# Expert tiles of a mixture-of-experts layer: gathered rows turned by a transposing DMA instead of TensorE and ScalarE, with deeper rings

## The diff under test

The gathered rows are no longer turned by TensorE and copied by ScalarE. SyncE issues one transposing DMA per tile, from `g_in` to `xg`, which becomes a ring of four. The two PSUM banks of the turned rows go to up and gate, which now have four banks; `act_hi`, `act_lo` and `act_t` become rings of three. TensorE turns the activation two rounds behind up and gate (one before) and makes the down product three rounds behind (two before); ScalarE's and VectorE's orders follow. The gather ring has nine places, and gathers run eight ahead. One int32 of padding shifts the buffers behind `home`.

```diff
--- before.py
+++ after.py
@@ -58,8 +58,10 @@
 HROW = 2 * D + 2 * NE
 YROWS = TOKENS * TOP_K + 1 + TILES * P
 GROUP_AT = (TOKENS * 2 + 1, TOKENS * 3 + 1, TOKENS, 0)
-GBUF = 8
-AHEAD = 7
+GBUF = 9
+AHEAD = 8
+XBUF = 4
+DEEP = 3
 YBUF = 4
 
 IN_PLACE = (4, 5, 6)
@@ -319,13 +321,13 @@
         owner = c6([TILES - NE, NE], F32)
         n_beyond = c6([TILES - NE], F32)
         wrap = c6([TILES - NE], F32)
-        home = c6([TILES - NE], I32)
+        home = c6([TILES - NE + 1], I32)[:, 0:TILES - NE]
         g_in = c6([GBUF, HROW], F16)
-        xg = c6([2, 2 * KB, P], F16)
+        xg = c6([XBUF, 2 * KB, P], F16)
         sg = c6([2, D], F32)
-        act_hi = c6([2, D], F16)
-        act_lo = c6([2, D], F16)
-        act_t = c6([2, 2 * KB, P], F16)
+        act_hi = c6([DEEP, D], F16)
+        act_lo = c6([DEEP, D], F16)
+        act_t = c6([DEEP, 2 * KB, P], F16)
         y = c6([YBUF, D], F32)
         y_gate = c6([TILES], F32)
         picked = c6([NE], F32)
@@ -457,8 +459,7 @@
         home_ready = sem("home_ready")
         trash_made = sem("trash_made")
         rows_in = [sem(f"rows_in{i}") for i in range(GBUF)]
-        xg_turned = sem("xg_turned")
-        xg_ready = sem("xg_ready")
+        xg_moved = [sem(f"xg_moved{i}") for i in range(XBUF)]
         m_hidden = sem("m_hidden")
         m_silu = sem("m_silu")
         m_act = sem("m_act")
@@ -642,6 +643,12 @@
                 expert_home(e)
             sp.wait_ge(h_rows, 3)
             sp.dma_start(h_store.rearrange("(t p) c -> p t c", p=P), hrow.bitcast(F32)).then_inc(h_stored, 16)
+            for i in range(TILES):
+                sp.wait_ge(rows_in[i % GBUF], 16 * (i // GBUF + 1))
+                if i >= XBUF:
+                    sp.wait_ge(m_hidden, i - XBUF + 1)
+                sp.dma_start_transpose(xg[:, i % XBUF, :, :], g_in[:, i % GBUF, 0:2 * D])\
+                    .then_inc(xg_moved[i % XBUF], 16)
             for i in range(YBUF):
                 sp.wait_ge(y_sent[i], 16 * len(range(i, TILES, YBUF)))
             for b in range(B):
@@ -1052,35 +1059,33 @@
             act.wait_ge(logits_shifted, 1)
             nc.scalar.activation(expw, expw, ACT.Exp).then_inc(logits_exp, 1)
 
-            def turned_in(i):
-                act.wait_ge(xg_turned, i + 1)
-                if i >= 2:
-                    act.wait_ge(m_hidden, i - 1)
-                nc.scalar.activation(xg[:, i % 2, :, :].rearrange("p k q -> p (k q)"), ps_h[:, i % 2, 0:2 * KB * P],
-                                     ACT.Copy).then_inc(xg_ready, 1)
-
             def turned_act(i):
                 act.wait_ge(act_turned, i + 1)
-                if i >= 2:
-                    act.wait_ge(m_out, i - 1)
-                nc.scalar.activation(act_t[:, i % 2, :, :].rearrange("p k q -> p (k q)"), ps_h[:, 4 + i % 2, 0:2 * KB * P],
-                                     ACT.Copy).then_inc(act_t_ready, 1)
-
-            turned_in(0)
-            for i in range(TILES):
-                if i + 1 < TILES:
-                    turned_in(i + 1)
+                if i >= DEEP:
+                    act.wait_ge(m_out, i - DEEP + 1)
+                nc.scalar.activation(act_t[:, i % DEEP, :, :].rearrange("p k q -> p (k q)"),
+                                     ps_h[:, 4 + i % 2, 0:2 * KB * P], ACT.Copy).then_inc(act_t_ready, 1)
+
+            def silu(i):
                 act.wait_ge(m_hidden, i + 1)
                 if i >= 2:
                     act.wait_ge(m_act, i - 1)
-                nc.scalar.activation(sg[:, i % 2, :], ps[:, 2 + i % 2, 0:D], ACT.Silu, scale=1.0 / WS)\
+                nc.scalar.activation(sg[:, i % 2, :], ps[:, i % 4, 0:D], ACT.Silu, scale=1.0 / WS)\
                     .then_inc(m_silu, 1)
-                if i:
-                    turned_act(i - 1)
+
+            def split_hi_act(i):
                 act.wait_ge(m_act, i + 1)
-                nc.scalar.activation(act_hi[:, i % 2, :], ps[:, 2 + i % 2, 0:D], ACT.Copy).then_inc(m_act_hi, 1)
-
-            turned_act(TILES - 1)
+                if i >= DEEP:
+                    act.wait_ge(act_turned, i - DEEP + 1)
+                nc.scalar.activation(act_hi[:, i % DEEP, :], ps[:, i % 4, 0:D], ACT.Copy).then_inc(m_act_hi, 1)
+
+            for i in range(TILES + 2):
+                if i < TILES:
+                    silu(i)
+                if i >= 2:
+                    turned_act(i - 2)
+                if i < TILES:
+                    split_hi_act(i)
 
 
         @block.vector
@@ -1596,14 +1601,14 @@
 
             def activate(i):
                 vec.wait_ge(m_silu, i + 1)
-                nc.vector.scalar_tensor_tensor(ps[:, 2 + i % 2, 0:D], ps[:, 2 + i % 2, D:2 * D], 1.0 / WS,
+                nc.vector.scalar_tensor_tensor(ps[:, i % 4, 0:D], ps[:, i % 4, D:2 * D], 1.0 / WS,
                                                sg[:, i % 2, :], ALU.mult, ALU.mult).then_inc(m_act, 1)
 
             def split_act(i):
                 vec.wait_ge(m_act_hi, i + 1)
-                if i >= 2:
-                    vec.wait_ge(act_turned, i - 1)
-                nc.vector.tensor_tensor(act_lo[:, i % 2, :], ps[:, 2 + i % 2, 0:D], act_hi[:, i % 2, :], ALU.subtract)\
+                if i >= DEEP:
+                    vec.wait_ge(act_turned, i - DEEP + 1)
+                nc.vector.tensor_tensor(act_lo[:, i % DEEP, :], ps[:, i % 4, 0:D], act_hi[:, i % DEEP, :], ALU.subtract)\
                     .then_inc(m_split, 1)
 
             def gate_of(i):
@@ -1625,13 +1630,13 @@
                 nc.vector.tensor_scalar(y[:, i % YBUF, :], ps[:, 6 + i % 2, 0:D], gate_of(i), None, ALU.mult)\
                     .then_inc(y_ready, 1)
 
-            for i in range(TILES + 2):
+            for i in range(TILES + 3):
                 if i >= NE and i < TILES:
                     pick_gate(i)
                 if i < TILES:
                     activate(i)
-                if i >= 2:
-                    weigh(i - 2)
+                if i >= 3:
+                    weigh(i - 3)
                 if i < TILES:
                     split_act(i)
             for b in range(B):
@@ -2020,15 +2025,6 @@
                           stop=(i == T * TOP_K - 1))
             last.then_inc(counted, 1)
 
-            def turn_in(i):
-                pe.wait_ge(rows_in[i % GBUF], 16 * (i // GBUF + 1))
-                if i >= 2:
-                    pe.wait_ge(xg_ready, i - 1)
-                for k in range(2 * KB):
-                    last = nc.tensor.transpose(ps_h[:, i % 2, k * P:(k + 1) * P], g_in[:, i % GBUF, k * P:(k + 1) * P],
-                                               ident_h[:, :])
-                last.then_inc(xg_turned, 1)
-
             def slot_of_tile(i):
                 if i < NE:
                     if i in IN_PLACE:
@@ -2044,13 +2040,13 @@
                 return w if i < NE else w.rearrange("p a n -> p (a n)")
 
             def hidden(i, slot):
-                pe.wait_ge(xg_ready, i + 1)
-                if i >= 2:
-                    pe.wait_ge(m_split, i - 1)
+                pe.wait_ge(xg_moved[i % XBUF], 16 * (i // XBUF + 1))
+                if i >= 4:
+                    pe.wait_ge(m_split, i - 3)
                 n = 0
                 for k in range(KB):
                     for x_half, w_half in ((0, 0), (0, 1), (1, 0)):
-                        last = mm(ps[:, 2 + i % 2, :], xg[:, i % 2, x_half * KB + k, :],
+                        last = mm(ps[:, i % 4, :], xg[:, i % XBUF, x_half * KB + k, :],
                                   weights(hidden_weights(slot, w_half, k), i), start=(n == 0), stop=(n == 5))
                         n += 1
                 last.then_inc(m_hidden, 1)
@@ -2062,7 +2058,7 @@
                 for half, src in enumerate((act_hi, act_lo)):
                     for k in range(KB):
                         at = (half * KB + k) * P
-                        last = nc.tensor.transpose(ps_h[:, 4 + i % 2, at:at + P], src[:, i % 2, k * P:(k + 1) * P],
+                        last = nc.tensor.transpose(ps_h[:, 4 + i % 2, at:at + P], src[:, i % DEEP, k * P:(k + 1) * P],
                                                    ident_h[:, :])
                 last.then_inc(act_turned, 1)
 
@@ -2073,23 +2069,20 @@
                 n = 0
                 for k in range(KB):
                     for a_half, w_half in ((0, 0), (0, 1), (1, 0)):
-                        last = mm(ps[:, 6 + i % 2, 0:D], act_t[:, i % 2, a_half * KB + k, :],
+                        last = mm(ps[:, 6 + i % 2, 0:D], act_t[:, i % DEEP, a_half * KB + k, :],
                                   weights(down_weights(slot, w_half, k), i), start=(n == 0), stop=(n == 5))
                         n += 1
                 last.then_inc(m_out, 1)
 
             slots = {}
-            turn_in(0)
-            for i in range(TILES + 2):
-                if i + 1 < TILES:
-                    turn_in(i + 1)
+            for i in range(TILES + 3):
                 if i < TILES:
                     slots[i] = slot_of_tile(i)
```

(8 more changed lines are left out.)

## What the kernel has to compute

```python
x = x + _L0_xattn_ref(_layernorm(x), ctx_2048)
x = x + _L0_ffn_ref(_layernorm(x), ...)
x = x + _L1_xattn_ref(_layernorm(x), ctx_2048, mask, ...)
x = x + _L1_ffn_ref(_layernorm(x), ...)

# the end of _L1_ffn_ref
h = _rms(x, ff_ln_w)
logits = h @ wg
topv, topi = jax.lax.top_k(logits, TOP_K)          # TOP_K = 4 of 16
gate = jax.nn.softmax(topv, -1)
weights = jnp.zeros_like(logits).at[bidx, sidx, topi].set(gate)
a = jax.nn.silu(jnp.einsum('bsd,edh->bseh', h, w1)) * jnp.einsum('bsd,edh->bseh', h, w3)
y = jnp.einsum('bseh,ehd->bsed', a, w2)
moe = jnp.einsum('bsed,bse->bsd', y, weights)
return x + moe
```

## Where the time went without the edit

| | before |
|---|---|
| median of 3 runs (lowest to highest) | 862.88 us (862.2 to 867.16) |
| the profiled execution's time, and its span | 865.87 us, 864.1 us |
| busy: PE, PEld, DVE, ACT, POOL | 635.8, 454.1, 566.2, 459.5, 464.9 us |
| the same in 700 to 720 us: PE, DVE, ACT, POOL | 16.28, 7.91, 11.31, 11.55 us |
| the same in 780 to 800 us: PE, DVE, ACT, POOL | 16.34, 8.15, 10.20, 11.53 us |
| mean granted TensorE clock of the span | 0.895 |
| granted TensorE clock in 720 to 740, 740 to 760, 780 to 800 us | 1.00, 0.85, 0.87 |
| DMA queue q0 (GpSimd's gathers and scatters) in 660 to 840 us | 23.8% of 16 engines' time |

### Its profile

The page is one execution under the profiler, slowest core; times in us unless marked ns, Lnnn a source line. Parts: engine busy times, 40 slices in busy tenths (PEclk is TensorE's granted clock), DMA queues, the critical chain, the costliest instruction groups (busy, mean ns, idle before and its releaser), DMA issues.

```text
span 864.1 us, 16768 instructions
## 1 busy us (share of the span) xinstructions
PE 635.8 (74%) x5869; PEld 454.1 (53%) x5869; DVE 566.2 (66%) x1434; ACT 459.5 (53%) x1241; POOL 464.9 (54%) x424
## 2 busy tenths in 40 slices
PE   0427974587888447898999999999853688888970
PEld 0113753465666324676777777777642355555540
DVE  5998488779788877656675775666557533434345
ACT  4823450387688114676676767766632255555540
POOL 1042672289879133757685876665432356555530
PEclk9957997789999778999999999999995699988895
DMA  9400311255455200001001000003018122222317
GB/s 286 164 0 1 98 50 49 74 166 163 148 181 185 73 1 1 1 2 38 1 2 38 1 2 2 1 2 148 2 40 340 52 76 88 78 81 80 83 56 249
DMA packets 39116, 67.00 MB, mean 78 GB/s; under 512 B 5057, under 2 KB 31425, under 8 KB 38529
## 3 DMA queue, kind: packets, MB, share of 16 engines
q1 hardware_dynamic: 34528, 53.31, 18.5%
q0 software_dynamic: 4512, 12.71, 5.1%
HBM read 47.46 MB, written 18.55 MB: 76 GB/s over the span
## 4 chain that ended last, share of the span: by engine, by line
PE 53%; DVE 22%; issue 9%; ACT 6%; POOL 5%; another core or an unknown queue 2%; DMA 2%; SPq 1%; ACTq 0%; POOLq 0%; DVEq 0%
PE ps L1756 10%; PE ps L2053 7%; PE ps L1973 5%; PE ps L1957 5%; PE ps L1940 5%; PE ps L2076 3%; PE ps L1901 2%; PE ps L1813 2%; ACT arena L937 2%; PE ps L1723 2%; PE ps L1925 2%; PE ps L1923 2%; PE ps L1683 2%; PE ps L2065 1%
## 5 line engine op out<-in xcount | busy, mean ns | idle before, releaser
L795 POOL TENSOR_TENSOR arena<-arena,tiny 128x512 f32<-128x512 f32 x64 | 93.8, 1466 | 79.0 <-DVE tiny L1463 79.0
L1021 ACT ACTIVATE arena<-ps,tiny 128x128 f32<-128x128 f32 (+1 forms) x256 | 104.0, 419 | 40.8 <-DVE tiny L1452 40.6
L1459 DVE COPY arena<-ps 128x512 f32<-128x512 f32 x64 | 44.3, 691 | 85.6 <-PE ps L1940 85.6
L2053 PE MATMUL ps<-arena 128*128 (+1 forms) x282 | 79.4, 425 | 3.2 <-issue 2.8
L836 POOL DMA_INDIRECT y_store<-arena x47 | 46.5, 989 | 58.0 <-DVE arena L1625 50.3
L1756 PE MATMUL ps<-arena,xt_hi 128*128 128x512 f16 (+1 forms) x224 | 63.5, 369 | 3.6 <-DVE xt_lo L1241 3.0
L1599 DVE SCALAR_TENSOR_TENSOR ps<-ps,arena 128x256 f32<-128x256 f32 x47 | 20.3, 433 | 68.4 <-issue 37.0
L830 POOL DMA_INDIRECT arena<-h_store,arena x47 | 46.0, 979 | 33.2 <-DVE arena L1585 19.2
L1957 PE MATMUL ps<-arena 128*64 128x128 f32 x768 | 57.0, 284 | 8.3 <-DVE arena L1467 8.3
L1452 DVE TENSOR_REDUCE tiny<-ps 128x4 f32<-128x512 f32 x64 | 60.9, 952 | 1.2 <-PE ps L1925 0.9
L1923 PE MATMUL ps<-arena 128*128 128x128 f16 (+1 forms) x256 | 58.4, 247 | 0.2 <-ACT arena L1000 0.2
(11 more groups left out here) (293 smaller groups left out, 1800.1 us busy)
## 6 DMA issues: line engine op xcount, KB each, us to landing
e_store<-arena SPq DMA_DIRECT2D x13, 768.0 KB, 4.2
arena<-e_store SPq DMA_DIRECT2D x13, 768.0 KB, 8.5
work<-w_dram SPq DMA_DIRECT2D x27, 256.0 KB, 4.7
xn<-w_dram SPq DMA_DIRECT2D x21, 256.0 KB, 4.6
arena<-w_gate_up_t_dram SPq DMA_DIRECT2D x2, 1024.0 KB, 9.2
arena<-wq_dram SPq DMA_DIRECT2D x2, 1024.0 KB, 7.7
arena<-wo_dram SPq DMA_DIRECT2D x2, 1024.0 KB, 5.4
work<-y_store SPq DMA_DIRECT2D x8, 256.0 KB, 5.3
```

What stands on the lines that cost most here:

```text
L795: nc.gpsimd.tensor_tensor(p, p, arec[:, u % 4, :].unsqueeze(2).broadcast_to([P, GH, L]), ALU.mult)\
L1021: nc.scalar.activation(ap_[u % 3][:, h, 0:L], head_scores(u, h), ACT.Exp, bias=anm[:, u % 4, h:h + 1], accum_out=asum[:, u % 4, h:h + 1]). ...
L2053: last = mm(ps[:, 2 + i % 2, :], xg[:, i % 2, x_half * KB + k, :], weights(hidden_weights(slot, w_half, k), i), start=(n == 0), stop=(n == 5))
```

## Expected

TensorE was taken to set the expert tiles' pace, waiting for VectorE's split where it stops. Of at most 15.3 + 18.0 = 33 us, some 23 us saved less 3 us given back made 863 - 20 = 843 us, range 828 to 885.

## On the chip

Change in run time: -0.4%.

| | before | after |
|---|---|---|
| median of 28 runs (lowest to highest) | 862.86 us (859.07 to 867.28) | 859.02 us (853.63 to 866.35) |
| ratio to before, with its 95% interval | | 0.996 (0.9942 to 0.9977) |
| the profiled execution's time, and its span | 865.87 us, 864.1 us | 855.49 us, 853.6 us |
| busy: PE, PEld, DVE, ACT, POOL | 635.8, 454.1, 566.2, 459.5, 464.9 us | 619.2, 441.1, 565.3, 434.4, 464.9 us |
| first product of a tile, last product's scatter issued | 682.7, 841.1 us | 684.2, 830.4 us |

The change gains 3.8 us of the median (862.86 - 859.02).

The account below looks back on a forecast made before the run.

Parts of the forecast that it names:

- GpSimd as a floor that leaves room: Expert tiles: GpSimd's two issues and gaps need 2.56 us per tile, allowing 107 us for 42 tiles, what the bound leaves TensorE.
- 20 us net: Whole kernel: some 23 us saved and 3 us given back, from 863 to 843 us.
- the 12 stops: TensorE's waits for VectorE's split of the activated tile, 18.0 us; turning one tile later should remove most.
- its bound: Upper bound of the saving in the expert tiles: 15.3 us of turning plus 18.0 us of stops, 33 us.
- stops with a nameless releaser: Some stops show ScalarE and VectorE released by something the profile can't name; these may stay; no size given.
- the sum: Expert tiles: 15.3 + 18.0 = 33 us at most, some 23 us expected, 3 us given back, 20 us net.
- TensorE's share: Four turning matmuls per expert tile removed from TensorE: 0.39 us per tile, 15.3 us for 39 tiles.
- the longer start: First tile waits for one more DMA and the deeper pipeline has one more step: about 3 us together.
- The feared 4 us per tile: Transposing DMA queue at about 4 us per tile, above 3.33: 897 us; slower by over 1% had chance 0.26.

## Looking back

### Why the forecast direction was right and the size was wrong

**The main cause.** GpSimd has two issues per tile, the gather of 0.97 us and the scatter of 0.99 us, and having both is what holds the expert tiles back, before the change and after it. The change does not touch them. With gathers left out the kernel before takes 829.9 us in place of 862.9, and the changed one 816.6 us in place of 859.0; with the scatters left out and the gathers kept the changed one takes 818.5 us. The change, worth 13.3 us when GpSimd has one issue per tile, is worth 3.8 us when it has two.

**How it looks in the traces.** Two issues and the 0.30 us behind each make 2.56 us per tile. TensorE alone needs 2.47 us per tile on average before the change and 2.17 us after it (the distance of two scatters without gathers, 700 to 790 us). So wherever the tiles flow, GpSimd issues without pause, for about 5 us at a time before and in about half of the bursts for 7.4 us after. During such a burst or just behind it, releases from TensorE (its signals that a product is done) reach ScalarE and VectorE late: in the changed kernel the silu of products shown as done at 751.77 us starts at 755.49 us. Nothing gets weighed, GpSimd runs dry, TensorE stops. In the kernel that scatters its first four tiles only, such a wait of 4.17 us ends at 710.62 us, behind six issues almost in a row; once GpSimd has one issue per tile, no more is shown up to 790 us. TensorE's stops before the activation's turn, 18.0 us in 12, became stops before the down product, 22.3 us in 8.

**The step that failed: GpSimd as a floor that leaves room.** The prediction took GpSimd's 2.56 us per tile for a floor, 107 us for the stretch of 140 us, and counted on the time above it as room, so that most of what TensorE was freed of would be saved. But the kernel before already took 3.36 us per tile with GpSimd idle for 45.6 us before its scatters. Those pauses were not room: they follow the bursts, because the tiles to be sent are held up by the late releases. The 2.56 us alone do not give the time of either kernel (3.36 and 3.17 us per tile); what lies above them goes with the late releases, with the pauses behind them and with a granted clock of 0.90 between 700 and 820 us, and how much each adds was not measured. The forecast saving of 20 us net was a median gain of 3.8 us.

**The stops.** The prediction said that a whole further tile of distance between the split and its turn would remove most of the 12 stops, 18.0 us of its bound. It did remove the wait of the activation's turn for the split, but the late releases stayed and TensorE stopped at the next instruction in its order. With the deeper order alone the kernel took 859.6 us, which can't be told from before (ratio 0.9937 to 1.0007). The remark that stops with a nameless releaser may stay was right, and it held for the very stops that the sum counted on.

**The direction.** That the sign came out right says little for the sum. The deeper order alone reached the median of the whole change, and giving the turning to the DMA on top of it added nothing that can be told. The other half alone, the transposing DMA with the old order, took 865.4 us, but in a kernel whose activation steps worked on another tile's PSUM bank for half of the tiles, so it is weak evidence.

**TensorE's share was sized too high.** The prediction took 0.39 us per tile for four turning matmuls, their busy time. In the chain of waits of the kernel before without gathers they take 0.22 us, and the tiles there are 2.47 us apart, against 2.17 us in the changed kernel without gathers: 0.30 us per tile, 47 x 0.30 = 14.1 us, near the 13.3 us measured, in place of 47 x 0.39 = 18.3 us. These 13.3 us also carry the longer start: in the profiled executions of the two full kernels the first product of a tile came 1.5 us later in the changed one (684.2 in place of 682.7 us).

**The transposing DMA.** The feared 4 us per tile did not come: without gathers the transposes cost nothing that shows (816.6 us with them, 818.1 us without), at one tile every 2.17 us. SyncE needs 1.19 us to issue one of 128 x 512 halves, and the first tile's took 3.25 us from the start of its issue to its landing:

```profile
L650 SPq DMA_TRANSPOSE arena<-arena x47: 1188/1190/2081, 680.9 to 819.5; - x47
```

```profile
680.86 3.25 DMA arena<-arena
```

The first row is the list of the line's instructions in the changed kernel (ns least, median, most; first and last start), the second is of its chain that ended last. The Trainium skill, "VectorE: DVE Perf Modes", section "The three transpose paths", gives 390 ns for a 128 x 128 bf16 block on TensorE and 1309 ns by the DMA. The trace here has four blocks in 0.39 us of TensorE's busy time and in 3.25 us of the DMA's: both below four times the page's figures, and the measured ones decide. Beside gathers and scatters the transposes are not free: with 43 of them left out the kernel takes 853.8 us, 5.2 us less than the changed one. Which part of this is the work of the DMA engines, whose busy share between 700 and 820 us is 0.55 with all transposes and 0.30 without those 43, and which is a changed rhythm of the bursts, is not settled.

**What stays open.** That late releases go with two issues per tile on GpSimd is shown by taking away either kind of issue in the changed kernel, and the gathers in the kernel before. By what path an issue on GpSimd delays a release of TensorE is not shown by any run, nor whether it is the pace of the issues, their sum against TensorE's need, or having a gather and a scatter under way together: each run that took away issues took away their transfers too. The late releases also do not measure the loss: with only the deeper order the profile names them for 13.0 us of ScalarE's and VectorE's waits between 700 and 790 us, against 22.5 us before and 21.5 us in the changed kernel, at nearly the same time (859.6, 862.9 and 859.0 us). The load of the DMA engines is not it: in the changed kernel without gathers their busy share is 0.60 between 740 and 760 us, and TensorE does not stop once.

### What to carry to other kernels

Add up each engine's issues per tile, DMA issues of GpSimd with their gaps included, and compare the sum with what the busiest engine needs when nothing stops it. Where the two are close, as 2.56 and 2.47 us here, try first what the kernel takes with some of those issues left out; only that showed here that the queue mattered, as its 45.6 us of pauses looked like room. A floor from such a sum is not a forecast of the time: here the tiles took 3.2 to 3.4 us. Price work taken from a pipelined engine by the distance from tile to tile with and without it, not by its busy time.

### What the runs showed of the hardware that was not expected

- Releases from TensorE came up to about 4 us late (4.53 us of "remote" idle before a silu in the changed kernel, 4.17 us in the one with four scatters) while or just after GpSimd issued four or more indirect DMAs, most of them 0.30 us apart, and no such wait is shown between 700 and 790 us in the kernels without gathers, where it issued one per tile.
- The granted clock was 0.90 between 700 and 820 us in the kernel before and in the changed one, where TensorE stops again and again, and 1.00 in every window of 20 us from 700 to 780 us without gathers, where it was busy for at least 19.85 us of each 20. The stops alone do not give the clock: with only the deeper order it was 0.97 between 700 and 820 us, although TensorE had 10 stops of together 11.5 us before the down product between 690 and 820 us.
- A row of GpSimd's indirect DMA ends at 0.97 us, yet the last scatter's data landed 2.41 us after the start of its issue. The Trainium skill, "Perfetto Trace Analysis", section "DMA Instruction — SWDGE (GPSIMD)", says that the profiler's end of such an instruction is the end of making descriptors, not of moving data; by that page, the trace agrees (0.97 us for the row against 2.41 us until the landing).
